# A row's nodes in four parts of 25 instead of five of 20, with three one-hot tiles on ScalarE and two on VectorE

## What was changed

PARTS goes from 5 to 4, so that a part has 25 nodes and a pick matmul 400 columns instead of 320; a tile is picked by 8 matmuls instead of 10. Set a goes from three tiles to two and set b from two to three. The slices follow.

```diff
-TRIPLE = 3
-PAIR = 2
-PICKED = TRIPLE + PAIR
+PICK_A = 2
+PICK_B = 3
+PICKED = PICK_A + PICK_B
...
-PARTS = 5
+PARTS = 4
...
-        hots_a = sb("hots_a", [P, PARTS * TRIPLE * P], F32R)
-        hots_b = sb("hots_b", [P, PARTS * PAIR * P], F32R)
+        hots_a = sb("hots_a", [P, PARTS * PICK_A * P], F32R)
+        hots_b = sb("hots_b", [P, PARTS * PICK_B * P], F32R)
...
-                    for k in range(TRIPLE):
+                    for k in range(PICK_A):
                         last = pick_unit(k, hot_a, k)
...
-                    for k in range(PAIR):
-                        last = pick_unit(TRIPLE + k, hot_b, k)
+                    for k in range(PICK_B):
+                        last = pick_unit(PICK_A + k, hot_b, k)
...
-                        last = nc.scalar.activation(hot_b[:, m, :], code_s[j][:, TRIPLE * P:], ACT.Abs,
+                        last = nc.scalar.activation(hot_b[:, m, :], code_s[j][:, PICK_A * P:], ACT.Abs,
                                                     bias=rowpart_neg[0:ROWS, m:m + 1])
...
-                    last = v.tensor_scalar(hot_a[:, m, :], code_s[j][:, 0:TRIPLE * P], rowpart[0:ROWS, m:m + 1],
+                    last = v.tensor_scalar(hot_a[:, m, :], code_s[j][:, 0:PICK_A * P], rowpart[0:ROWS, m:m + 1],
                                            None, ALU.is_equal)
...
-                    mul_step(picked_a, slice(0, TRIPLE), slice(0, TRIPLE), s_mul_a)
+                    mul_step(picked_a, slice(0, PICK_A), slice(0, PICK_A), s_mul_a)
...
-                    mul_step(picked_b, slice(TRIPLE, PICKED), slice(TRIPLE, PICKED), s_mul_b)
+                    mul_step(picked_b, slice(PICK_A, PICKED), slice(PICK_A, PICKED), s_mul_b)
```

More of the change, by code:

```diff
@@ L165, in gnn @@
         picked = sb("picked", [P, PICKED * D * PART])
-        picked_a = picked[:, 0:TRIPLE * D * PART].rearrange("p (k d s) -> p k d s", k=TRIPLE, d=D)
-        picked_b = picked[:, TRIPLE * D * PART:].rearrange("p (k d s) -> p k d s", k=PAIR, d=D)
+        picked_a = picked[:, 0:PICK_A * D * PART].rearrange("p (k d s) -> p k d s", k=PICK_A, d=D)
+        picked_b = picked[:, PICK_A * D * PART:].rearrange("p (k d s) -> p k d s", k=PICK_B, d=D)
         squares = picked[0:ROWS, 0:COLS * D].rearrange("p (j d) -> p j d", d=D)
@@ L897, in picked_a_step @@
                     dve.wait_ge(s_mul_a, c + 1 + done)
-                    v.tensor_reduce(zx[j][:, 0:TRIPLE, FEAT, :], picked_a, AX.X, ALU.add).then_inc(s_red_a, 1)
+                    v.tensor_reduce(zx[j][:, 0:PICK_A, FEAT, :], picked_a, AX.X, ALU.add).then_inc(s_red_a, 1)
                 def picked_b_step(r, j, first):
@@ L904, in picked_b_step @@
                         dve.wait_ge(s_red_b, c + done)
-                    mul_step(picked_b, slice(TRIPLE, PICKED), slice(TRIPLE, PICKED), s_mul_b)
+                    mul_step(picked_b, slice(PICK_A, PICKED), slice(PICK_A, PICKED), s_mul_b)
                     dve.wait_ge(s_mul_b, c + 1 + done)
-                    v.tensor_reduce(zx[j][:, TRIPLE:PICKED, FEAT, :], picked_b, AX.X, ALU.add).then_inc(s_red_b, 1)
+                    v.tensor_reduce(zx[j][:, PICK_A:PICKED, FEAT, :], picked_b, AX.X, ALU.add).then_inc(s_red_b, 1)
                 def product(j, tiles, of):
```

## The computation

```python
def _nnconv(x, src, dst, edge_attr, ew, eb, rw, rb):
    W = (edge_attr @ ew + eb).reshape(edge_attr.shape[0], x.shape[1], rw.shape[1])
    xj = x[src]
    msg = jnp.einsum('ei,eio->eo', xj, W)
    agg = jax.ops.segment_sum(msg, dst, num_segments=x.shape[0])
    return agg + x @ rw + rb

h = jnp.maximum(_layernorm(x), 0.0)
for i in range(2):
    h = jax.nn.relu(_batchnorm(_nnconv(h, src, dst, edge_attr, ...), gamma[i], beta[i]))
h = jax.nn.relu(_nnconv(h, src, dst, edge_attr, ...))
out = x + h @ pred_w + pred_b
```

## Where the time went without the edit

| | before |
|---|---|
| time, median of three | 7166.87 us |
| the profiled execution, its span | 7170.03 us, 7168.2 us |
| granted TensorE clock, mean | 0.993 |
| PE / DVE / ACT / POOL busy | 98% / 91% / 75% / 74% |
| one pick matmul, set a / set b (125 x 320) | 312 / 314 ns |
| Abs of ScalarE into hots_b, 125 x 256 | 498 ns |
| compare of VectorE into hots_a, 125 x 384 | 425 ns |

### Its profile

The page is one execution under the profiler, slowest core; times in us unless marked ns, Lnnn a source line. Parts: engine busy times, 40 slices in busy tenths (PEclk is TensorE's granted clock), DMA queues, the critical chain, the costliest instruction groups (busy, mean ns, idle before and its releaser), DMA issues.

```text
span 7168.2 us, 197655 instructions
## 1 busy us (share of the span) xinstructions
PE 7059.5 (98%) x61790; PEld 6529.8 (91%) x61790; DVE 6502.6 (91%) x11117; ACT 5346.9 (75%) x16494; POOL 5319.7 (74%) x5527
## 2 busy tenths in 40 slices
PE   6999999999999899999999999989999999999999
PEld 6999999999999699999999999969999999999997
DVE  8999999999999799999999999979999999999996
ACT  5777777777777577777777777757777777777775
POOL 6777777777777677777777777767777777777775
PEclk8999999999999999999999999999999999999999
DMA  2122211211212122221112112112222211211121
GB/s 64 32 33 32 32 32 32 32 32 32 33 32 32 26 32 32 32 33 32 32 32 33 32 32 33 32 26 33 32 32 32 32 32 32 32 32 32 32 33 28
DMA packets 620034, 232.59 MB, mean 32 GB/s; under 512 B 431106, under 2 KB 619055, under 8 KB 619732
## 3 DMA queue, kind: packets, MB, share of 16 engines
q1 hardware_dynamic: 444596, 186.77, 10.2%
q0 software_dynamic: 175392, 45.25, 9.6%
HBM read 225.53 MB, written 5.94 MB: 32 GB/s over the span
## 4 chain that ended last, share of the span: by engine, by line
PE 33%; POOL 31%; issue 17%; DMA 10%; DVE 7%; DVEq 1%; POOLq 1%; SPq 0%; ACT 0%; ACTq 0%
POOL zxs L430 31%; PE ps_p L517 26%; DMA zxs<-h_table,src_s 6%; DVE zxs L911 4%; DMA src_s<-in_src 4%; PE ps_g L546 3%; PE ps_g L564 1%; DVE hots_a L825 1%; DVE picked L884 1%; PE ps_g L562 0%; PE ps_p L607 0%; PE ps_p L609 0%; DVEq L932 0%; PE ps_p L605 0%; DVE zxs L907 0%
## 5 line engine op out<-in xcount | busy, mean ns | idle before, releaser
L430 POOL DMA_INDIRECT zxs<-h_table,src_s x5481 | 5257.9, 959 | 1742.4 <-issue 1593.2
L517 PE MATMUL ps_p<-h_split,hots_a 125*128 125x320 f32 x23490 | 3647.4, 312 | 30.8 <-DVE hots_a L825 18.1
L517 PEld LDWEIGHTS ps_p<-h_split,hots_a 125*128 125x128 f32 x23490 | 3461.4, 188 | 32.4 <-DVE hots_a L825 18.9
L654 ACT ACTIVATE hots_b<-code_s,rowpart_neg 125x256 fp32r<-125x256 f16 x3915 | 1651.8, 498 | 1591.9 <-PE ps_p L517 1562.5
L517 PE MATMUL ps_p<-h_split,hots_b 125*128 125x320 f32 x15660 | 2505.4, 314 | 0.0
L517 PEld LDWEIGHTS ps_p<-h_split,hots_b 125*128 125x128 f32 x15660 | 2299.0, 188 | 175.5 <-issue 175.5
L668 ACT ACTIVATE onehot<-iota,fact_s 128x32 f32<-128x32 f32 x9396 | 2066.2, 306 | 14.8 <-DMA fact_s<-x_all 14.8
L911 DVE TENSOR_TENSOR zxs<-ps_g,zxs 128x1536 f32<-128x1536 f32 x783 | 1376.3, 1758 | 297.9 <-DMA zxs<-h_table,src_s 243.7
L884 DVE TENSOR_TENSOR picked<-ps_p,masks 128x960 f32<-128x960 f32 (+1 forms) x1566 | 1544.2, 986 | 43.6 <-PE ps_p L517 16.8
L825 DVE TENSOR_SCALAR hots_a<-code_s,rowpart 125x384 fp32r<-125x384 f16 x3915 | 1407.1, 425 | 88.6 <-PE ps_p L517 66.9
L660 ACT ACTIVATE hots_b<-hots_b 125x1280 fp32r<-125x1280 f32 x783 | 998.2, 1275 | 24.9
(11 more groups left out here) (116 smaller groups left out, 915.1 us busy)
## 6 DMA issues: line engine op xcount, KB each, us to landing
code_s<-code_table SPq DMA_DIRECT2D x783, 156.2 KB
zxs<-h_table,src_s POOLq DMA_INDIRECT x5481
attr_s<-in_edge_attr SPq DMA_DIRECT2D x783, 48.0 KB
src_s<-in_src SPq DMA_DIRECT2D x783, 6.0 KB
fact_s<-facts_table SPq DMA_DIRECT2D x780, 9.0 KB
facts_table<-x_all SPq DMA_DIRECT2D x1, 2349.0 KB, 7.5
g_sum<-in_dst SPq DMA_DIRECT2D x1, 1566.0 KB, 16.0
h_table<-zxs SPq DMA_DIRECT2D x12, 125.0 KB
```

The lines of the kernel that those rows point to most:

```text
L430: pool.indirect_dma_start(out=to, out_offset=None, in_=h_table, in_offset=bass.IndirectOffsetOnAxis(ap=rows[:, t:t + 1], axis=0)).then_inc ...
L517: last = mm(ps_p[:, bank, 0:PART * D], hot[:, m, k * P:(k + 1) * P], h_split[:, h, m, :], start=(m == 0 and h == 0), stop=(m == PARTS - 1 ...
L654: last = nc.scalar.activation(hot_b[:, m, :], code_s[j][:, TRIPLE * P:], ACT.Abs, bias=rowpart_neg[0:ROWS, m:m + 1])
```

## Forecast, written ahead of the run

The loop through pick b was to bound the kernel: 4.74 + 0.15 + 0.87 + 4.2 to 4.5 = 9.95 to 10.3 us; 1.2 to 1.5 us more over 783 chunks adds 920 to 1200 us. Predicted 8250 us, range 8030 to 8430.

## Timing with the edit

Change in run time: +19.4%.

The changed kernel takes 8559.67 us (median of four runs, 8556.64 to 8560.5) against 7167.22 us of the kernel before: ratio 1.1943, 95% interval 1.1924 to 1.1962. It is 1392 us slower.

The account below looks back on a forecast made before the run.

Parts of the forecast that it names:

- loop of waits: In the chunk loop, pick b through VectorE, product and sum to next pick b: about 7.9 to 8.1 us becoming 9.95 to 10.3.
- TensorE's idle time of over 1 us ahead of the sum: Pick a, shrunk to 16 matmuls, no longer covers VectorE, so TensorE stands idle over 1 us before the sum.
- VectorE's stretch: VectorE's multiply of b to the end of the product, 3.56 us before, becomes 4.74 us.
- ScalarE's larger one-hots: ScalarE's one-hots grow to roughly 3.7 us instead of 3.4 and are still ready in time.
- one loop time by 783 chunks: 1.2 to 1.5 us more in each of 783 chunks is 920 to 1200 us; the rest stays.
- the length of pick b: TensorE's pick b goes from 20 matmuls to 24 longer ones, from 3.20 us to 4.2 to 4.5 us.
- The lower end: Pick b matmuls of 400 columns spaced 0.168 us apart, if only columns count.
- The upper end: Pick b matmuls of 400 columns spaced 0.183 us apart, with the same excess over the columns as at 320.
- rule of a fixed excess: Pick b's matmul spacing keeps its excess over column time: 0.152 us for 133 ns of columns before, 0.183 us at 400.
- GpSimd's gathers: Seven gathers fill the 8.77 us period before; they would hold about 7160 us if the loop stayed under it.

## Review

### Why the prediction had the mechanism and missed the size

**The main cause.** The time goes into a loop of waits in every chunk: end of pick b (TensorE's matmuls that fetch the tiles whose one-hots ScalarE makes), VectorE's multiply and reduce of b, the product, the sum, the next pick b. It cannot overlap with itself, because the next pick b stands behind the sum on TensorE. Before, its terms added up to 7.8 us (3.56 + 0.15 + 0.87 + 3.20 + 0.04), under a period of about 8.8 us, so it was hidden. With three tiles in b and 400 elements a tile it is 10.41 to 10.43 us in the trace. Moving the tile alone, with five parts, took 8058.98 us and a loop of 9.96 us; four parts alone, with two tiles in b, took 7349.93 us; both together take 8559.67 us. With the changed kernel's work left as it is, and only pick b issued ahead of the sum, the time fell to 7869.92 us. So the moved tile makes the loop the limit (892 us alone). The larger parts cost 183 us by themselves and 501 us on top of the moved tile: some 370 us because their multiply and reduce now lie on the loop, and 131 us in half-clock stretches, which the moved tile alone did not bring.

**Right: which loop, and that it would come to light.** The prediction said slower, and named this loop and TensorE's idle time of over 1 us ahead of the sum; the trace has 1.77 us there.

**Right: VectorE's stretch.** From multiply of b to the end of the product the prediction had 4.74 us, worked out from the rows at 640 and 960 elements; the trace has 4.70 to 4.73 us, with 1407 and 1403 ns for 1200 elements.
The Trainium skill, "VectorE: DVE Perf Modes", in the section on the TRN2 errata, gives (N + 151) / 0.96 ns for an fp32 `tensor_tensor` add. For the multiplies here, which read PSUM, that would be an estimate of 1407 ns at 1200 elements and 991 ns at 800; the trace has 1407 and 991, so it agrees there. At 640 elements, in the kernel before, it would be 824 ns, and the trace has 815.

**Right: ScalarE's larger one-hots are in time.** They were ready 2.03 us before pick b, and in a run that cut their Relu from 1487 to 526 ns the kernel took 8558.07 us, the same.

**Wrong: all of TensorE's time was taken at full clock.** The prediction multiplied one loop time by 783 chunks and had no term for the clock, without a reason. In the changed kernel the granted clock falls to half within 85 of the 783 pick b's, and such a pick b takes 6.18 instead of 4.63 us. On the two pages the same matmuls of pick b are busy 3762.8 us here and 3631.7 us with pick b ahead of the sum, where the clock does not fall in this way. That is 131 us, and since pick b lies on the loop it is 131 us of the time.

**Wrong: the length of pick b.** The prediction took one matmul of 400 columns to start 0.168 to 0.183 us after the one before it, the columns at 2.4 GHz and either nothing or a fixed excess on top, and so pick b at 4.2 to 4.5 us. Measured is 4.64 us, that is (4.64 - 0.344) / 23 = 0.187 us apart on average. The lower end was against the rows of the kernel before: there 320 columns, 0.133 us at 2.4 GHz, took 0.152 us. The upper end was a slip: 0.152 - 0.133 + 0.167 is 0.186 us, not 0.183, and one matmul of 400 columns takes 0.344 us by itself, not the 0.31 us of 320. With these two the prediction's own rule of a fixed excess gives 4.62 us. So most of the miss is in the working, and little of it in the rule. In the traces the first two matmuls of a pick b start 0.25 us apart at 320 columns and 0.29 us at 400, and the others 0.147 and 0.182 us, which is 0.013 and 0.015 us over the columns at 2.4 GHz. Pick a, off the loop, came out longer in the same way: 3.17 us where about 2.9 us was said.
The Trainium skill, "TensorE: Matmul & The Clock Gate", section "Back-to-back issue gap", gives N / 2.4 + 2.5 ns for an isolated gap at full clock, an estimate of 169 ns at 400 columns and 136 ns at 320, and says that in a stream of pairs of weight load and matmul both set the spacing. The traces have 187 and 150 ns on average, and 182 and 147 ns after the first two matmuls, at a granted clock of 1.00; each matmul here has a weight load of its own, and the measurement decides.

**What each miss is worth.** The mean period is 8.82 us before and 10.44 us after in the chunks that keep the full clock. Over 783 chunks the difference is some 1265 us. With the 131 us of half clock it makes 1396 us, against 1386.5 us between the two profiled spans. So at full clock the loop as it is would have given about 8430 us, at the very end of the range of 8030 to 8430 us around 8250, and what carried the time out of the range is the half-clock stretches. Of the 310 us between 8250 and 8559.67 us, some 180 us are the loop, above all pick b, and 131 us the clock.

**Not shown.** The prediction gave the period of the kernel before to GpSimd's gathers. TensorE is busy in all 1000 of the 1000 us there as well, and no run tells which of the two set it. The cost of the loop does not hang on it.

### What to carry to other kernels

When work moves from one half of a double step to the other, add up every cycle of waits through both engines, not each engine's busy time: here a chain of five operations that was 1 us shorter than the period became the limit once two of them grew by 0.6 us each and a third by 1.4 us. Two engines that were each under 85% busy and shared the whole chain in turns (53% and 43%) were the mark of the loop, and a change of issue order that opened it (690 us) told it from too much work. Before a time for a new size goes into a range, work out the size already measured by the same rule: a rule that gives 0.133 us for the 0.152 us on record is no lower end. And where a change makes TensorE pause in every chunk, leave room in the range for half clock: here it cost 131 us, though with the tile alone moved such pauses cost nothing of the kind.

### What the runs showed of the hardware that was not expected

- Pick matmuls with a weight load each went almost by their columns alone: 30 of 320 columns took 4.65 to 4.67 us and 24 of 400 columns 4.60 to 4.65 us, 20 of 320 took 3.18 to 3.20 and 16 of 400 took 3.15 to 3.18 us. Fewer, larger matmuls over the same columns won at most some hundredths of a microsecond.
- The granted clock fell to half while TensorE was at work, within 2 us after a pause of 1.79 us had ended. In the chunk loop it did so 85 times in the changed kernel (mean clock 0.978) and 85 times in the one with the short Relu (0.977). With pick b ahead of the sum, with four parts alone and with the tile alone moved (all 0.994) it did not come back chunk after chunk in this way, though the last of these pauses 1.26 us ahead of a sum. What makes the clock fall was not tried.
  The Trainium skill, "TensorE: Matmul & The Clock Gate", Part 1, says that the events of the clock gate in a trace know two rates only, half and full. The windows agree: whole microseconds at 0.50 lie between others at 1.00, and the values between are means of windows with a change in them.
